# First attention: the weights' rounding on GpSimd, and the decay product ahead of the scores

## The diff under test

The rounding of both weights moves from VectorE to GpSimd, between the values of the second quarter and the split of the second half's gates, and waits for the scales and for the second half's logarithms. VectorE keeps the scales (row maximum, division, reciprocal), now all ahead of the loop, and there also takes the value means of the third and fourth quarter in one pass instead of behind tiles 2 and 4. On TensorE each tile's decay product is issued ahead of its scores. One semaphore, `weight_scales`, is new.

```diff
@@ gpsimd
+            def quantize_weights(raw, top):
+                rows_step.link(pool.tensor_tensor(raw, raw, top[:, :].unsqueeze(2).to_broadcast(list(raw.shape)), ALU.mult))
+                rows_step.link(pool.tensor_scalar(raw, raw, MAGIC, None, ALU.add))
+                rows_step.link(pool.tensor_scalar(raw, raw, MAGIC + QMAX, MAGIC - QMAX - 1, ALU.min, ALU.max))
+                rows_step.link(pool.tensor_scalar(raw, raw, MAGIC, None, ALU.subtract))
+
             split_g(0)
             values(0)
             values(1)
+            pool.wait_ge(sm.weight_scales, 2)
+            pool.wait_ge(sm.logf, 2)
+            quantize_weights(m.gu_raw, m.gu_top)
+            quantize_weights(m.dn_raw, m.dn_top)
+            rows_step.link(pool.tensor_scalar(m.dn_diag, m.ident[:, :], m.dn_scale[:, 0:1], None, ALU.mult))
+            pool.sem_inc(sm.whole_weights, 1)
             split_g(1)
@@ vector
+            def late_value_means():
+                dve.wait_ge(sm.c_in[2], 16)
+                dve.wait_ge(sm.c_in[3], 16)
+                mean = m.value_mean[:, QT * NH0 * 2:]
+                step.link(dve.tensor_reduce(mean, m.C[:, QT * 2:, :].rearrange("p i (h d) -> p (i h) d", d=DH0), AX, ALU.add))
+                dve.tensor_scalar(mean, mean, 1.0 / DH0, None, ALU.mult).then_inc(sm.value_mean, 2)
...
-            def quantize_weights(at):
...
-                if at in (1, 5):
-                    step.link(dve.tensor_tensor(raw, raw, top[:, :].unsqueeze(2).to_broadcast(list(raw.shape)), ALU.mult))
-                if at in (2, 6):
-                    step.link(dve.tensor_scalar(raw, raw, MAGIC, None, ALU.add))
-                if at in (3, 6):
-                    step.link(dve.tensor_scalar(raw, raw, MAGIC + QMAX, MAGIC - QMAX - 1, ALU.min, ALU.max))
-                if at in (4, 7):
-                    step.link(dve.tensor_scalar(raw, raw, MAGIC, None, ALU.subtract))
-                if at == 7:
-                    dve.tensor_scalar(m.dn_diag, m.ident[:, :], m.dn_scale[:, 0:1], None, ALU.mult).then_inc(sm.whole_weights, 1)
+            def weight_scales(raw, top, scale):
+                step.link(dve.tensor_reduce(top[:, :], raw, AX, ALU.max, apply_absolute_value=True))
+                step.link(dve.tensor_scalar(scale[:, :], top[:, :], 1.0 / QMAX, None, ALU.mult))
+                dve.reciprocal(top[:, :], scale[:, :]).then_inc(sm.weight_scales, 1)
...
             value_mean(0)
-            value_mean(1)
+            dve.wait_ge(m.ffn0_loaded, 80)
+            weight_scales(m.gu_raw, m.gu_top, m.gu_scale)
             dve.wait_ge(sm.bias_in, 64)
             dve.wait_ge(sm.gates_done, GROUPS)
             dve.tensor_scalar(m.gate_strips[:, 1, :], strip_banks[1], m.gate_bias[:, 0:1], None, ALU.add).then_inc(sm.strips_out[1], 1)
-            for part in range(5):
-                quantize_weights(part)
+            value_mean(1)
+            weight_scales(m.dn_raw, m.dn_top, m.dn_scale)
+            late_value_means()
...
-                if n in (2, 4):
-                    value_mean(2 + (n == 4))
...
                 if n == 7:
                     row_max(1)
-                    quantize_weights(5)
-                if n == 8:
-                    quantize_weights(6)
-                    quantize_weights(7)
@@ tensor
                 if n + AHEAD < TILES:
+                    decay(n + AHEAD)
                     scores(n + AHEAD)
-                    decay(n + AHEAD)
                 values(n)
```

More of the change, by code:

```diff
@@ L1973, in build @@
                             "log1p", "logf", "summed", "g", "g_max_order", "max_order_turned", "g_turned", "gmax", "gmax_turned", "g_high", "g_split", "gmax_split", "g_out", "gmax_out",
-                            "row_max", "cumsum_out", "built", "exp_max", "scored", "decayed", "exped", "weighed", "av_done", "sums_out", "head_var",
+                            "row_max", "cumsum_out", "built", "weight_scales", "exp_max", "scored", "decayed", "exped", "weighed", "av_done", "sums_out", "head_var",
                             "head_root", "hidden", "scaled", "x_added", "pool", "row_stats", "normal", "x_normed", "whole_weights", "turned_weights", x_in=4, c_in=4, ct_in=4, strips_out=2, rows_in=2)
```

## What the kernel has to compute

```python
# first attention (S = 64 rows, 8 heads of 16), for q = layernorm(x), k = v = ctx
log_f = log_sigmoid(gi @ fgate_w.T + fgate_b);  cs = cumsum(log_f)
log_D = where(tril, cs[:, None] - cs[None, :], -inf) + ig[None, :]
D = exp(log_D - max(log_D))
C = (qk / sqrt(dh)) * D
h = (C / (maximum(abs(C.sum(-1)), exp(-max_log_D)) + EPS)) @ v
x = x + tanh(g_xattn[0]) * head_layernorm(h) * out_w

# first feed-forward
def _weight_fake_quant(w):
    scale = max(abs(w), axis=1, keepdims=True) / 127
    return clip(round(w / scale), -128, 127) * scale
xq = _act_fake_quant(layernorm(x), clip_x)
h = _act_fake_quant(silu(xq @ wq(w_gate).T) * (xq @ wq(w_up).T), clip_down)
x = x + tanh(g_ffn[0]) * (h @ wq(w_down).T)
```

## Where the time went without the edit

| | |
|---|---|
| median of 3 runs | 310.75 us (308.16 to 315.21) |
| profiled execution, its own time | 309.29 us |
| its span, slowest core (5) | 307.6 us; other cores 296.9 to 306.1 us |
| busy | PE 225.3 (73%), DVE 219.7 (71%), ACT 177.8 (58%), POOL 106.8 (35%) |
| tile products `c_t` on VectorE | 32 x 688 ns, from 51.9 to 124.6 us |

### One profiled run, no edit

One profiled execution on the slowest core, in us unless ns is written; L12 is line 12 of the kernel. 1 busy time (PEld: TensorE's weight loads), 2 busy tenths in 40 slices (PEclk: granted clock), 3 DMA queues, 4 the chain that ended last, 5 costly groups with the idle time before them and its releaser, 6 DMA issues. The chain is left out here.

```text
span 307.6 us, 5693 instructions; the slowest of 8 cores (296.9 to 307.6 us)
## 1 busy us (share of the span) xinstructions
PE 225.3 (73%) x2020; PEld 143.0 (46%) x2020; DVE 219.7 (71%) x525; ACT 177.8 (58%) x353; POOL 106.8 (35%) x158
## 2 busy tenths in 40 slices
PE   0078567994999999401566527889998669999996
PEld 0023234552545555300222104448798447888875
DVE  5569999879465878887299997683661744877782
ACT  1636683873546978553798828645461126856740
POOL 7700255057034663652765310076900000012211
PEclk9999998998557999955598855895999576999999
DMA  2979120010000000000569805200000000700001
GB/s 75 268 200 323 37 56 2 2 27 28 0 2 0 3 2 3 0 0 14 71 181 320 103 26 81 39 2 2 2 2 4 0 0 2 278 1 1 2 0 34
DMA packets 28184, 16.85 MB, mean 55 GB/s; under 512 B 16572, under 2 KB 24612, under 8 KB 27876
## 3 DMA queue, kind: packets, MB, share of 16 engines
q1 hardware_dynamic: 26828, 15.97, 19.9%
q10 hardware_dynamic: 1328, 0.53, 0.8%
HBM read 15.62 MB, written 0.87 MB: 54 GB/s over the span
## 5 line engine op out<-in xcount | busy, mean ns | idle before, releaser
L704 PE MATMUL banks<-q_masked,context 64*64 64x256 f32 x256 | 40.7, 445 | 0.0
L1707 POOL TENSOR_TENSOR KT<-KT,stage_xt 128x512 f32<-128x512 f32 x6 | 7.8, 1296 | 71.2 <-DVE stage_xt L1736 71.2
L850 ACT ACTIVATE decay<-banks 128x512 f32<-128x512 f32 x32 | 19.0, 597 | 17.4 <-PE banks L712 17.0
L722 PE MATMUL banks<-values,c_t 128*64 128x34 f32 x512 | 23.5, 241 | 6.6 <-DVE c_t L493 6.6
L1785 ACT ACTIVATE W_raw<-banks,b_cols 128x512 f32<-128x512 f32 x32 | 21.1, 686 | 11.2 <-PE banks L1807 9.5
L493 DVE TENSOR_TENSOR c_t<-banks,decay 128x512 f32<-128x512 f32 x32 | 21.8, 688 | 7.8 <-PE banks L722 3.7
L722 PEld LDWEIGHTS banks<-values,c_t 128*64 128x64 f32 x512 | 19.8, 153 | 14.8 <-DVE c_t L493 7.8
L786 ACT ACTIVATE q_masked<-q_masked,q_mask 128x512 f32<-128x512 f32 x32 | 22.7, 728 | 0.0
L704 PEld LDWEIGHTS banks<-q_masked,context 64*64 64x64 f32 x256 | 17.4, 151 | 9.2 <-issue 3.7
L84 DVE BATCH_NORM_STATS2 row_stats<-X 128x6 f32<-128x128 f32 x72 | 15.4, 280 | 7.5 <-DMA X<-in_x_dram 4.3
L1727 DVE TENSOR_TENSOR h_l<-W_raw,h_h 128x512 fp32r<-128x512 f32 x32 | 20.6, 683 | 0.0
(11 more groups left out here) (350 smaller groups left out, 600.5 us busy)
## 6 DMA issues: line engine op xcount, KB each, us to landing
context<-in_ctx_t_dram SPq DMA_DIRECT2D x4, 512.0 KB, 13.6
C<-in_ctx_v_dram SPq DMA_DIRECT2D x4, 512.0 KB, 7.1
W_raw<-in_W_dram SPq DMA_DIRECT2D x1, 2048.0 KB, 9.9
C<-weight_dram SPq DMA_DIRECT2D x2, 1024.0 KB, 6.2
X<-in_x_dram SPq DMA_DIRECT2D x3, 512.0 KB, 11.6
pos_right<-pos_dram SPq DMA_DIRECT2D x12, 64.0 KB
X<-in_x_dram ACTq DMA_DIRECT2D x1, 512.0 KB, 15.0
CT<-in_ctx_t_dram SPq DMA_DIRECT2D x1, 256.0 KB, 4.0
```

Source lines behind the costliest of these rows:

```text
L704: ins = pe.matmul(out[half, :, c, :], context[half, tokens], m.q_masked[half, :, tokens], start=True, stop=True)
L722: ins = pe.matmul(banks[6 + n % 2][S * c:S * (c + 1), 2 * W * k:2 * W * (k + 1)], m.c_t[n % 2][:, P * k + S * c:P * k + S * (c + 1)], tile ...
L850: act.activation(m.decay[n % len(m.decay)][:, :], banks[4 + n % 2], ACT.Exp).then_inc(sm.exped, 1)
```

## Timing with the edit

Run time went down by 4.5%.

The changed kernel takes 296.0 us (median of 4 runs, 295.92 to 297.21) against 311.5 us before on the same chip (4 runs): the ratio is 0.9545, with a 95% interval of 0.946 to 0.963. The medians are of all runs; the ratios count fast runs alone, those not slowed by a lower clock on one die. By the counted runs the gain is 14.1 us (310.4 to 296.3), by the medians 15.5. The time is inside the range of 292 to 305 us, 2.5 us under the predicted one.

The account below looks back on a forecast made before the run. TensorE was taken to set the pace in the first attention's loop; about 4.4 us of starvation, 8.5 of half clock and 1 at the start made 14 us, capped at 12, giving 298.5 us, between 292 and 305.

Parts of the forecast that it names:

- the place behind tile 8 is what costs: First attention's loop: VectorE's down-weight scalar operations, slow beside GpSimd's work, starve TensorE after tile 8; removal saves about 4.4 us.
- the low clock came from the stall: Behind tile 8: if TensorE's starvation caused some 20 us at clock 0.50, removing it saves about 8.5 us more.
- 1 us for the start of the loop: Ahead of the first product: gate and up steps leave VectorE, late value means and both scales come in; only 1 us.
- the next slowest core caps the gain at 12 of 14 us: Across cores: those losing only 4 us to the low clock gain about 7, so 12 us of the 14 remain.
- 7 to 8 us on GpSimd: Moved rounding in GpSimd's 12.2 us gap: products 2.1, scalar operations 4.0, diagonal 0.2 us; with links 7 to 8 us.
- The strongest case against: GpSimd at twice the estimate: second half's rows 8 us late, TensorE starves there, clock falls again, 313 us; slower: chance 0.03.
- the order on TensorE is worth under 1 us: Each tile on TensorE: decay product ahead of scores gives ScalarE its input about 1 us earlier, worth under 1 us.

## Review

### Why the prediction was right, and the terms that were off

**The main cause.** The kernel took 15.5 us less (311.5 to 296.0 us) because two waits of TensorE for VectorE went away, and with them the half clock behind each. In the loop of the first attention TensorE sets the pace, at about 1.95 us a tile. Behind tile 8 VectorE rounded the down weights, and three of its scalar operations took 2.21, 1.97 and 1.85 us instead of about 0.3 because they ended only when GpSimd's running operation did; TensorE was idle for 4.42 us on every core, and on the slowest core it then ran 20 us at a granted clock of 0.50, its lower level of 1.2 GHz. At the loop's start VectorE rounded the gate and up weights, one scalar operation again slow beside GpSimd's work (2.17 us instead of 0.56), and TensorE waited 1.3 to 3.4 us; in the profile before, the clock fell behind this wait on core 2 (0.50 from 52 to 56 us) but not on the slowest core. With the rounding on GpSimd the loop takes 59.1 to 59.8 us on every core instead of 65.7 to 74.6 us.

**The step "the place behind tile 8 is what costs": right.** With the down weights' rounding left on VectorE and only moved from tiles 7 and 8 to tile 12, where GpSimd is idle, each scalar operation took at most 0.34 us and the kernel took 303.7 us against 314.0. The Trainium skill, GPSIMD Engine Reference, Key points, says that GpSimd shares its SBUF interfaces with VectorE and contends with VectorE's instructions that run in a two-port mode or have two SBUF inputs; the trace agrees, for the scalar operations in the numbers above and for two SBUF inputs with an operation on 64 columns that took 1.91 us beside GpSimd's product (in the kernel with six reductions added behind tile 8) and 0.26 us without it. It shows, too, that VectorE's reductions and its products with PSUM operands do not suffer: 1.21 us and 0.69 us with GpSimd busy or idle.

**The step "the low clock came from the stall": right.** With six reductions that compute nothing needed put on VectorE behind tile 8 of the otherwise changed kernel, TensorE was idle for 4.16 us, the clock fell to 0.50 behind it, and the kernel took 305.5 us where it took 295.6 without them: 9.9 us for a wait of 4. The sum had 13 us for this part, 4.4 of waiting and 8.5 of half clock (20 x (1 - 31/55) is in fact 8.7); putting the wait back cost 9.9 us, and moving the down weights' rounding to tile 12 had gained 10.3. The Trainium skill, TensorE: Matmul & The Clock Gate, Part 1: The HAM clock gate, puts it as "the default state is throttled, and activity releases the throttle"; the trace agrees in the direction, as each low stretch in the loop begins behind an idle TensorE.

**The term "1 us for the start of the loop": mis-sized, the main miss.** I counted VectorE's time ahead of the first product, which indeed moved by only 1 us (median 50.6 to 49.6 us), and not what TensorE's wait there does to its clock. With the down weights' rounding moved to tile 12 but the gate and up rounding still on VectorE the kernel took 303.7 us, 8.1 us above the 295.6 us with both roundings moved on the same chip (5.5 us by its two fastest runs of four, 300.4 and 301.8); its slowest core waited 3.39 us at the start and then ran at 0.50 until past 68 us. These 5.5 to 8.1 us also hold the 1.57 us for which TensorE still waited in the loop. From the other side, the changed kernel with a stall of 4.16 us put back behind tile 8, and no wait at the start, took 305.5 us, 8.5 us less than the kernel before on that chip. And with a pause of VectorE put ahead of the first tile of the changed kernel, the wait was 1.7 to 4.5 us and the time 305.1 us. So the start was worth some 5 to 9 us and not 1; the runs bound it and do not price it.

**The term "the next slowest core caps the gain at 12 of 14 us": without a basis.** By the prediction's own terms no core came to cap it: with 14 us off, the slowest span, 307.6 us, ends at 293.6; with 14 off the next one, 306.1, at 292.1; with 7 off the two that lost least, 299.0 and 296.9, at 292 and 290. Those two gained 7 to 9 us (to 290.1 and 289.8), and the spans now end within 5.7 us of each other instead of 10.7. That the time came within 2.5 us of the forecast is therefore in part luck: the start was priced too low and 2 us were taken off for the cap, but the late stall, at 13 us against 9.9 to 10.3 measured, was priced too high.

**The term "7 to 8 us on GpSimd": half as long again, without effect.** The rounding took 11.4 us. I priced all six scalar operations by one that has two operations in it, at 617 ns for 512 columns. The two-operation form did keep that rate (0.83 us for 768 columns), but the four with a single operation took 2.15 us for 768 and 1.1 us for 352, 6.5 us together. The second half's rows came 4.5 us late for that, yet their last transfer was issued 5.6 us before the decay that reads them. The strongest case against, GpSimd at twice my estimate (15 us), was thus half true already; whether the margin would have held there was not tried.

**The step "the order on TensorE is worth under 1 us": right for the changed kernel.** The rounding alone gave 295.6 us, as much as both together gave (ratios 0.943 and 0.955 to the kernel before on their own chips, with overlapping intervals). The order alone gave 313.1 us against 314.0, in runs from 307.7 to 315.3, which are too scattered to exclude a small gain. That ScalarE's earlier start has no one waiting for it is argued and not measured.

**Left open.** Why the same wait costs one core 4 us of half clock and another 20 us. The experiments show the fall, not what ends it: TensorE is busy throughout at the lower clock on the cores that stay low. Open too is how much of the half clock ahead of the loop, which the changed kernel still has (0.50 from 48 to 52 us on its slowest core), could be won.

### What to carry to other kernels

Where TensorE sets the pace, price a wait of 2 to 4 us by the granted clock of the stretch behind it and not by its length; here about 4 us of waiting cost 10. Look for such waits on every core and at the start of a loop too, since the slowest core decides, and a wait whose price differs by core counts near its worst case. Before work leaves an engine for its load, see what runs beside it: here the same scalar operation on the same engine took a sixth of the time four tiles later.

### What the runs showed of the hardware that I had not expected

On GpSimd a scalar instruction with one arithmetic operation in it took longer than one with two, on the same tile, fp32 in and out. Groups of the changed kernel on core 3 (busy us, mean ns):

```profile
L304 POOL TENSOR_SCALAR gu_raw<-gu_raw 128x768 f32<-128x768 f32 x1 | 2.1, 2142 | 0.1
...
L302 POOL TENSOR_SCALAR dn_raw<-dn_raw 128x352 f32<-128x352 f32 x1 | 1.1, 1130 | 0.1
...
L303 POOL TENSOR_SCALAR gu_raw<-gu_raw 128x768 f32<-128x768 f32 x1 | 0.8, 827 | 0.1
...
L303 POOL TENSOR_SCALAR dn_raw<-dn_raw 128x352 f32<-128x352 f32 x1 | 0.5, 479 | 0.1
```

L303 is the clip with minimum and maximum, L302 and L304 a single addition and subtraction: 2.3 to 2.6 times as long. The kind of operation does not explain it alone: an addition and a multiplication in one instruction took 616 ns for 512 columns, near the clip's rate, though with bf16 out; a single minimum was not run. The Trainium skill, GPSIMD Engine Reference, Engine selection, calls one-input work on GpSimd "roughly line-rate"; at 827 ns for 768 columns against 560 ns for VectorE's undisturbed pass over the same tile before the change, the clip takes one and a half times as long, and the single operations, at 2142 ns, nearly four times.

A wait as short as 2.3 us was enough for the fall: with the down weights alone back on VectorE, five of eight cores dropped behind it. With their rounding at tile 12 the wait was 1.57 us, and five of eight cores still dropped, for about 4 us. With the pause at the loop's start two cores stayed at 0.50 through five stretches of 4 us in which TensorE was busy for all 4.00 us.
